# Score operands of 64 rows per head and row-tiled score products in a four-layer attention and expert kernel

## What was changed

Each head has its own 64 rows in both operands: 6 blocks of 8, then a mask row and two rows for the maximum, and key rows of -1 against those two. A key operand's slice now holds a pair of heads, so `scores` and `scores_t` work on a pair at a time, as two products with `tile_position` (0, 0) and (64, 0) into two PSUM banks. The keys' buffers are three, of half the size each, preset to -1 by `minus` on GpSimd; buffer 0 serves layers 0 and 3, 1 layers 1 and 4, 2 layer 2. Layer 0's keys are computed with tokens on the rows, cut in three parts there, turned by TensorE and copied into place; no DRAM store and load is left for them, and no DMA of special or mask rows. Layers 1 to 3 still go through DRAM, all their loads being issued by SyncE. The expert weights have 11 slots for 10, and the plan's leads and durations were set anew.

```diff
-SPECIAL = 112
-MASKED, ALL = SPECIAL + 1, SPECIAL + 5
+UNMASKED, MASKED, ALL = DH * BLOCKS, DH * BLOCKS + 1, DH * BLOCKS + 3
+KEY_BUFFER = (0, 1, 2, 0, 1)
-SLOTS = 10
+SLOTS = 11
...
-        KOPS = sb("KOPS", [P, 2, HEADS, SK], BF16)
+        KOPS = sb("KOPS", [P, 3, NP, SK], BF16)
-        HK = sb("HK", [P, NT, HEADS, HALF], BF16)
+        HK = sb("HK", [P, KT, HEADS, HALF], BF16)
...
+            def half(m, n): return slice(HALF * m, HALF * m + n)
+            def minus(n, i):                                             # pool
+                x = HK[:, i, :, :]... if n == 0 else KOPS[:, n, 2 * i:2 * i + 2, :]...
+                if n:
+                    pool.wait_ge(*done("maxima", 0, 0, 0))
+                pool.memset(x.bitcast(F32), MINUS_ONES).then_inc(*ends("minus"))
+            def first_k_high(i):                                         # act
+                copy(HK[:, 2 * i:2 * i + 2, :, DH * x:DH * y]..., in_two(bank("first_keys", i), y - x))
+            def first_k_rest(i):                                         # dve
+                tt(KREST..., bank("first_keys", i)..., first_part(i, K_HI[0]), ALU.subtract)
+            def first_k_mid(i):                                          # act
+                copy(HK[:, 2 * i:2 * i + 2, :, DH * x:DH * y]..., in_two(KREST[...], y - x))
+            def first_k_low(i):                                          # dve
+                tt(first_part(i, K_LO[0]), KREST..., first_part(i, K_MID[0]), ALU.subtract)
+            def first_copied(kind, i):                                   # act for i = 0, 2; dve for 1, 3
+                copy(KOPS[:, 0, 2 * i:2 * i + 2, :], bank("first_key_rows", i, dt=BF16)...)
...
+            def first_keys():
+                pe.wait_ge(*loaded("ctx"))
+                pe.wait_ge(*done("natural", "k", 0))
+                for k in range(KT):
+                    ins = pe.matmul(bank("first_keys", k // 2)[:, tile(k % 2)], CTX[:, tile(k)], query_weights(5), start=True, stop=True)
+            def first_key_rows(i):
+                for j in range(2):
+                    for k in range(KT):
+                        p = 2 * i + j
+                        ins = pe.transpose(bank("first_key_rows", i, dt=BF16)[:, tile(KT * j + k)],
+                                           HK[:, k, 2 * p:2 * p + 2, :].rearrange("k m c -> k (m c)"), IDB[:, :])
...
-            def scores(a, t, h):
-                pe.matmul(bank("scores", a, t, h)[:, 0:n], QOP[0:MASKED, h // 2, tile(t)], KOPS[0:MASKED, a % 2, h, 0:n],
-                          start=True, stop=True).then_inc(*ends("scores"))
+            def scores(a, t, p):
+                n, rows = keys_in(a), UNMASKED if a else MASKED
+                for m in range(2):
+                    ins = pe.matmul(bank("score", a, t, 2 * p + m)[:, 0:n], QOP[half(m, rows), p, tile(t)], KOPS[half(m, rows), KEY_BUFFER[a], p, 0:n],
+                                    start=True, stop=True, tile_position=(HALF * m, 0))
+                ins.then_inc(*ends("scores"))
...
                 for k, (x, q0) in enumerate(places_):
                     for m, o in enumerate(heads):
-                        ins = pe.matmul(o[:, x:x + P - q0], KOPS[0:ALL, a % 2, 2 * p + m, tile(k)], QOP[0:ALL, p, t * P + q0:(t + 1) * P],
-                                        start=a != 2 and k == 0 and (a < 4 or m == 0), stop=True, skip_group_check=True)
+                        ins = pe.matmul(o[:, x:x + P - q0], KOPS[half(m, ALL), KEY_BUFFER[a], p, tile(k)], QOP[half(m, ALL), p, t * P + q0:(t + 1) * P],
+                                        start=a != 2 and k == 0, stop=True, skip_group_check=True, tile_position=(HALF * m, 0))
```

More of the change, by code:

```diff
@@ L143 @@
 ON = {
-    "pe": "warm fill keys values turn project query_rows scores shift_rows scores_t sums rows cols out forward_turn route up down "
+    "pe": "warm fill first_keys first_key_rows keys values turn project query_rows scores shift_rows scores_t sums rows cols out forward_turn route up down "
           "gates_turn gates_bias conv_turn conv own_keys own_key_rows own_values own_back",
-    "act": "act_load k_place_act loaded kept high placed_a shifted exps summed c_kept forward_kept act gates_kept k_high k_mid v_kept table "
+    "act": "act_load loaded first_k_high first_k_mid first_k_copied_a kept high placed_a shifted exps summed c_kept forward_kept act gates_kept k_high k_mid v_kept table "
            "padded convolved own_k_high own_k_copied_a own_v_kept",
-    "dve": "warm_data wide_d root_scale stats scale rest mid low placed_v maxima recip divide added scaled inputs gates h weigh second k_rest k_masked "
-           "k_low mask_row specials spread own_part own own_k_rest own_k_mid own_k_low own_k_copied_v own_rows left left_own affine done",
-    "pool": "zeros identity identity_b wide root parts biased exponentials forward_bias ones numbers fixed stairs unseen own_bias left_bias "
+    "dve": "warm_data root_scale first_k_mask first_k_rest first_k_low first_k_copied_v stats scale rest mid low placed_v maxima recip divide added scaled inputs gates h weigh second k_rest k_masked "
+           "k_low spread own_part own own_k_rest own_k_mid own_k_low own_k_copied_v own_rows left left_own affine done",
+    "pool": "zeros minus unmask identity identity_b root parts biased exponentials forward_bias ones numbers fixed stairs unseen own_bias left_bias "
             "border natural",
-    "sp": "load expert k_store k_place k_special k_mask k_no_mask store",
+    "sp": "load expert k_store k_place store",
 }
@@ L158 @@
 LEAD = {
[L159 to L165, removed]
+        "divide": 43.0, ("down", 0, 1): -1.6, ("down", 1, 0): -3.8, ("down", 1, 1): -35.0, ("down", 2, 1): -10.7,
+        ("down", 3, 0): -24.5, "exps": -33.5, "forward_turn": 5.0, "kept": 22.0, "keys": -51.2, "maxima": -24.9, "out": 12.8,
+        "own_key_rows": 11.5, ("project", 2, 0): 14.0, ("project", 4, 0): -37.0, ("query_rows", 1, 0): -1.8, "recip": 8.4,
+        ("scores", 3, 1): 9.9, ("scores_t", 0, 0): 3.6, ("scores_t", 1, 0): 6.4, ("scores_t", 2, 1): 5.7,
+        ("scores_t", 3, 1): 22.6, "shift_rows": 12.3, ("sums", 1, 1): -20.0, ("up", 0, 0): -15.5, ("up", 1, 0): -4.8,
+        ("up", 2, 0): -10.9,
 }
@@ L197, in order @@
     def order(self):
-        left, then = {}, {x: [] for x in self.us}
+        left, then, tiled = {}, {x: [] for x in self.us}, False
         for step, after in self.after.items():
@@ L254, in order @@
                 emptied[tenant] = [x for x in dict.fromkeys(x for b in mine for x in emptied_by[b]) if ENGINE[x[0]] != "pe"]
+            if e == "pe" and tiled != (step[0] in ("scores", "scores_t")):
+                begin, tiled = begin + SWITCH, not tiled
             begun[step], ended[step] = begin, begin + self.us[step]
@@ L325, in plan @@
     last = None
-    for name, lag in (("ctx", 4.2), ("x", 3.3), ("wq0", 3.6), ("cols", 3.8), ("mask0", 3.0)):
+    for name, lag in (("ctx", 4.2), ("x", 3.3), ("wq0", 3.6), ("cols", 3.8), ("mask0", 3.5)):
         add(("load", name), us=0.47, lag=lag, behind=[last], rank=50.0)
@@ L350, in plan @@
     add(("loaded",), ("root_scale",), us=1.5, rank=3.0)
[L351 to L354, removed]
+    for i in range(4):
+        add(("minus", 0, i), us=0.5, rank=26.0)
+    for n in (1, 2):
+        for i in range(4):
+            add(("minus", n, i), ("maxima", 0, 0, 0), us=0.5)
     add(("zeros", "queries"), us=0.95, rank=25.0)
@@ L362, in plan @@
     add(("fixed",), us=0.1)
-    add(("specials",), ("identity",), us=1.3)
-    add(("mask_row",), load("mask0"), us=0.42)
+    for t in range(NT):
+        add(("unmask", t), ("shift_rows", 0, t, 1), us=0.2)
     for a in range(5):
         add(("natural", "q", a), weights(a, "q"), us=0.42)
-    add(("natural", "k", 4), weights(4, "k"), us=0.42)
+    add(("natural", "k", 0), weights(0, "k"), us=0.42, rank=5.0)
+    add(("natural", "k", 4), weights(4, "k"), ("first_keys",), us=0.42)
     for what, a in [("q", a) for a in BIASED_Q] + [("k", 4)]:
         add(("spread", what, a), load("cols"), ("identity",), us=0.26, behind=[("maxima", 0, 1, 15)] if a > 1 else ())
[L370 to L373, removed]
     add(("stairs",), ("exps", 0, 0, 0), us=1.6)
@@ L383, in plan @@
             ("scores", 0, 0, 0) if i < 2 else None, us=0.5, lag=5.5)
-    for a in range(4):
-        add(("keys", a), load("ctx"), weights(a, "k"), us=0.88, takes=[("keys", a)], behind=() if a else [("warm",)])
+    add(("first_keys",), load("ctx"), ("natural", "k", 0), us=0.88, takes=[("first_keys", i) for i in range(2)], behind=[("warm",)], rank=5.0)
+    add(("first_k_mask",), load("mask0"), *[("minus", 0, i) for i in range(4)], us=0.15)
+    for i in range(2):
+        add(("first_k_high", i), ("first_keys",), *[("minus", 0, n) for n in range(4)], us=copy(768), rank=5.0)
+        add(("first_k_rest", i), ("first_k_high", i), us=vector(256), empties=("first_keys", i), rank=5.0)
```

(65 more changed lines are left out.)

230 lines of the change are left out of this document (107 added, 123 removed).

## The program it belongs to

```python
# B=4 batch entries, 256 queries, 512 keys, width 128, 16 heads of 8
def attention(x, ctx, Wq, Wk, Wv, Wo, mask):          # layers 0 to 3: keys and values from ctx
    q, k, v = heads(x @ Wq), heads(ctx @ Wk), heads(ctx @ Wv)
    s = einsum('bhqd,bhkd->bhqk', q, k) / sqrt(8)
    s = where(mask, s, -inf)                          # layer 0: a key mask; 1: stairs, keys//4 <= query
    p = softmax(s)                                    # 2: scores zeroed by one mask, -inf by another
    return einsum('bhqk,bhkd->bhqd', p, v).merged @ Wo
def experts(x, router, W1, W2):                       # 8 experts, top 2; widths 512, 352, 256, 512
    g = gates(top2(x @ router))
    return sum(g[:, e] * (act(x @ W1[e]) @ W2[e]) for e in range(8))
# four layers of attention + experts, each with a residual and a layer norm;
# the last block has a convolution and an attention of its own over 256 keys ahead of its experts
```

## The kernel as it stood

| | us |
|---|---|
| median of 3 runs | 302.38 (301.66 to 302.95) |
| profiled execution, its own time | 301.59 |
| its span on the slowest core (core 2) | 299.8 |
| spans of all cores | 297.3 to 299.8 |
| granted TensorE clock, by core | 0.959 to 0.981 |
| PE busy | 273.1 (91%) |
| DVE busy | 193.3 (64%) |
| ACT busy | 160.7 (54%) |
| POOL busy | 57.8 (19%) |
| chain that ended last | PE 68%, DVE 9%, issue 9%, ACT 4%, DMA 3% |

### One profiled run, no edit

One profiled execution on the slowest core, in us unless ns is written; L12 is line 12 of the kernel. 1 busy time (PEld: TensorE's weight loads), 2 busy tenths in 40 slices (PEclk: granted clock), 3 DMA queues, 4 the chain that ended last, 5 costly groups with the idle time before them and its releaser, 6 DMA issues.

```text
span 299.8 us, 8293 instructions; the slowest of 8 cores (297.3 to 299.8 us)
## 1 busy us (share of the span) xinstructions
PE 273.1 (91%) x3173; PEld 217.4 (73%) x3178; DVE 193.3 (64%) x617; ACT 160.7 (54%) x323; POOL 57.8 (19%) x133
## 2 busy tenths in 40 slices
PE   8847999999999799999999999999889987877993
PEld 3412778899998568999997667999556765553793
DVE  8608886777478795456897872787899433843123
ACT  2310679866756468624346757433367852471461
POOL 8106301412104604002201000441110001010200
PEclk9997799999999999999999999999999998996899
DMA  3476966876575500500256000002820000000000
GB/s 86 118 104 197 253 191 161 296 162 175 125 220 183 167 2 2 102 8 2 86 155 217 2 3 2 3 0 90 261 75 2 2 2 0 2 1 2 0 2 9
DMA packets 14928, 26.01 MB, mean 87 GB/s; under 512 B 2297, under 2 KB 10026, under 8 KB 14890
## 3 DMA queue, kind: packets, MB, share of 16 engines
q1 hardware_dynamic: 14254, 25.03, 29.6%
q10 hardware_dynamic: 636, 0.46, 1.0%
HBM read 22.10 MB, written 3.21 MB: 84 GB/s over the span
## 4 chain that ended last, share of the span: by engine, by line
PE 68%; DVE 9%; issue 9%; ACT 4%; DMA 3%; POOL 3%; SPq 2%; POOLq 0%; DVEq 0%; ACTq 0%
PE PS L1590 16%; PE PS L1601 10%; PE PS L1538 10%; PE PS L1518 9%; PE PS L1492 7%; DVE NM L1199 4%; PE PS L1418 2%; PE PS L1514 2%; DMA KOPS<-k_rows 2%; PE PS L1465 2%; ACT PT L1023 2%; PE PS L1547 1%; DMA k_rows<-KPARTS 1%; POOL NEG2T L906 1%; DVE KOPS L844 1%
## 5 line engine op out<-in xcount | busy, mean ns | idle before, releaser
L1023 ACT ACTIVATE PT<-PS 128x1024 f32<-128x1024 f32 (+2 forms) x72 | 64.9, 943 | 14.7 <-PE PS L1518 12.5
L1199 DVE TENSOR_REDUCE NM<-PS 128x1 f32<-128x512 f32 (+1 forms) x96 | 56.1, 639 | 15.8 <-PE PS L1492 15.5
L1601 PE MATMUL PS<-W,H 128*128 128x128 f32 (+1 forms) x352 | 50.8, 278 | 0.0
L1590 PE MATMUL PS<-XNT,W 128*128 128x128 f32 (+1 forms) x384 | 49.6, 276 | 0.5 <-ACT XNT L974 0.5
L1492 PE MATMUL PS<-KOPS,QOP 113*128 113x512 bf16 (+1 forms) x144 | 44.7, 388 | 4.8 <-DMA KOPS<-k_rows 4.5
L1590 PEld LDWEIGHTS PS<-XNT,W 128*128 128x128 f32 (+1 forms) x384 | 45.7, 187 | 1.5 <-issue 1.4
L1601 PEld LDWEIGHTS PS<-W,H 128*128 128x128 f32 (+1 forms) x352 | 45.4, 191 | 1.2
L1518 PEld LDWEIGHTS PS<-QOP,KOPS 117*128 117x128 bf16 x544 | 34.0, 99 | 13.1 <-ACT QOP L974 3.0
L1518 PE MATMUL PS<-QOP,KOPS 117*128 117x128 bf16 (+3 forms) x544 | 40.4, 220 | 1.7 <-ACT QOP L974 0.8
L1047 ACT ACTIVATE H<-PS,C 128x128 f32<-128x128 f32 x96 | 28.8, 366 | 15.4 <-PE PS L1601 8.8
L1538 PE MATMUL PS<-PT,V 128*32 128x128 f32 (+3 forms) x1088 | 35.9, 271 | 0.6 <-ACT PT L1023 0.5
(11 more groups left out here) (187 smaller groups left out, 329.0 us busy)
## 6 DMA issues: line engine op xcount, KB each, us to landing
W<-in_we SPq DMA_DIRECT2D x16, 512.0 KB, 4.3
W<-in_we SPq DMA_DIRECT2D x8, 544.0 KB, 4.7
W<-in_we SPq DMA_DIRECT2D x8, 384.0 KB, 3.9
k_rows<-KPARTS SPq DMA_DIRECT2D x8, 192.0 KB, 4.1
KOPS<-k_rows SPq DMA_DIRECT2D x7, 192.0 KB
k_rows<-KPARTS SPq DMA_DIRECT2D x8, 128.0 KB, 4.3
WA<-in_wattn SPq DMA_DIRECT2D x4, 256.0 KB, 8.1
KOPS<-k_rows SPq DMA_DIRECT2D x7, 128.0 KB
```

The source lines that it names most:

```text
L1023: act.activation(o, x, ACT.Exp, scale=SCALE).then_inc(*ends("exps"))
L1199: dve.tensor_reduce(m, x, AX.X, ALU.max).then_inc(*ends("maxima"))
L1590: ins = pe.matmul(o[0:z, tile(2 * i + j)], W[:, wslot(l, e), w:w + z], x, start=True, stop=True)
L1601: ins = pe.matmul(bank("y", l, t, e)[:, 0:P], H[0:z, v % 4, j, :], W[0:z, wslot(l, e), w:w + P], start=(c == 0), stop=(c == last_chunk(l)) ...
```

## Forecast, written ahead of the run

It took the late first score product, behind a DRAM store and load, and later TensorE, the fullest engine, as bounds. 302.4 - 6.5 (head) - 2 (clock) - 6 (products) gave about 288 us, range 279 to 297.

## Measured

The kernel now needs 2.8% less time.

| | before | after |
|---|---|---|
| median, us (lowest to highest) | 302.66 (301.66 to 303.05) | 294.06 (292.22 to 294.53) |
| ratio after / before, 95% interval | | 0.9718 (0.9691 to 0.9745) |
| profiled execution, its own time / its span | 301.59 / 299.8 | 294.53 / 292.7 |
| spans of all cores | 297.3 to 299.8 | 286.9 to 292.7 |
| granted clock, by core | 0.959 to 0.981 | 0.956 to 0.973 |

The kernel is 8.6 us faster; 14.4 were forecast. In the new kernel L1518 is `scores`, L1538 `scores_t`, L1558 `sums`, L1610 and L1621 the expert products, L1201 and L1198 `maxima`, L1489 the turns of queries and maxima, L1420 the idle products.

What follows compares the result with a forecast made beforehand.

Steps and rivals of the forecast that it cites:

- The head: Start of the first attention: first score product at about 15 us, 8 us earlier, 1.5 given back by VectorE delays; 6.5 gained.
- The clock: First attention stage, clock 0.90 after the wait for keys: without that wait perhaps 2 us come back.
- The row tiles run side by side: Score products: if the two row tiles run side by side, 144 score products lose 15 us.
- The row tiles free 19 us of TensorE work: Products: 15 us from scores, 8 credited of 30 from 544 short products, 4 charged; 6 of the 19 counted.
- the charge for changes of tiling: Expert stages: 4 us charged against the TensorE work saved.
- VectorE's maxima stand close behind TensorE in the attention stages: Attention stages: because of VectorE's maxima, only 6 us of the 19 us less TensorE work are counted.
- The way to the other side: Row tiles not concurrent, drains adding some 10 us between expert products, head's gain lost to late weights: 305 us; slower 0.06.

## Looking back

### Why the kernel is 8.6 us faster, and not 14.4

The main cause of the gain is the earlier start of the first attention. The first layer's keys no longer go through DRAM, and the first score product starts at 14.1 us instead of 22.9 on the slowest cores, 8.0 us earlier on the mean of all cores. With the way through DRAM put back, row tiles kept, the kernel took 302.8 us: ratio to the kernel before 1.0015 (0.998 to 1.0049). With the row tiles alone replaced by whole-array products, early keys kept, it took 297.2 us. So the gain is 5.6 us for the early keys with what else came with the change (layout, three key buffers, 11 weight slots, a new order), and 3.1 us for the row tiles on top.

Where each kernel stands against the kernel before, by the mean of the eight cores of one profiled execution (us ahead; a minus sign is behind):

| at | changed kernel | whole-array products, early keys | row tiles, keys through DRAM |
|---|---|---|---|
| first score product | 8.0 | 7.5 | 0.7 |
| start of the first expert stage | 8.6 | 6.8 | 0.5 |
| end of the first expert stage | 7.2 | 5.8 | -0.3 |
| end of the second attention stage | 6.3 | 5.3 | -1.4 |
| end of the third expert stage | 5.9 | 3.5 | -2.6 |
| end | 8.6 | 3.8 | -1.0 |

The second column shows what the rest of the change costs: 7.5 us are gained at the first score product, and 3.7 of them are lost behind it. The difference of the first two columns is the row tiles: 4.8 us at the end (3.1 us in the medians of the slowest core, which lies 2.4 us above the cores' mean with row tiles and 1.3 without). It also tells why the kernel with row tiles but without early keys is no faster than the kernel before: it pays the same rest of the change, and what the row tiles bring goes into that. It would stand 1.1 us ahead if the parts simply added up; it stands 1.0 behind. The other 2 us stay open; its order of products differs too.

Point by point:

- *The head, 6.5 us gained: a start 8 us earlier, 1.5 given back.* The mechanism was right, and the start came as estimated, 8.0 us earlier on the cores' mean. Putting the way through DRAM back cost 8.7 us.
- *The clock, 2 us back in the first attention stage.* The clock came: it was 0.86 to 0.93 by core and is 0.95 to 1.00. The 2 us did not. With early keys and whole-array products this stage had clock 1.00 on all cores and took 34.2 us on their mean, against 33.5 before at 0.90; TensorE now works 13 idle products in it that it did not before. Head and clock together put that kernel 6.8 us ahead at the first expert stage, where 8.5 were forecast. With row tiles the second attention stage then lost clock: it fell to 0.77 to 0.87 where it had been 0.94 to 1.00, and in the profiled executions that stage went from 26.3 us to 28.9 on the slowest cores, from 27.0 to 27.9 on the mean. Nine idle products in that stage's 2.3 us gap raised its clock and took 1.0 us off it on the cores' mean, yet the kernel stayed at 293.6 us, as a later stretch grew by 1.1 us at a lower clock.
- *The row tiles run side by side.* Right: a pair's two products end in 0.39 us, as one did before; four heads' scores take 0.54 to 0.60 us up to the next start instead of 0.86, sixteen transposed products 0.62 instead of 1.06.
- *The row tiles free 19 us of TensorE work: 15 of scores and 8 of transposed scores, less 4 us for changes of tiling in the expert stages; 6 us of it arrive.* The step that failed here is the charge for changes of tiling. Each product counted up to the next one's start, from the first score product to the last experts, on the mean of the cores of the whole-array and the changed kernel: the scores take 10.6 us less and the transposed scores 9.4, so 20.0 where 23 were forecast; but the products between them take 9.7 us more, where 4 were charged. In the expert stages it is 2.2 us more, which eats the 2.1 us that the pairs save there. The rest, 7.5 us, is in the attention stages, which were charged nothing; part of that is the lower clock, but in the third attention stage, at clock 1.00 in both, it is about 2 us more against 3.8 saved. Between two blocks of expert products, pairs saved 0.45 us of score products and lengthened the expert products behind them by 0.40 us. Of the 10.3 us that were really freed, 4.8 reached the end on the cores' mean and 3.1 in the metric.
- *What the rest of the change costs: no term.* The forecast put it at nothing. With whole-array products it is 3.0 us, from 6.8 us ahead at the first expert stage to 3.8 at the end. Which part of it (the new order, the layout, the buffers, the slots) makes it stays open; none was tried alone.
- *VectorE's maxima stand close behind TensorE in the attention stages, so little arrives.* The runs do not bear this reason out. With maxima over half of the keys, 29 us less VectorE work in the two largest groups, the changed kernel gained only 2.6 us and the kernel before 3.6, and the difference between them stayed at 8.1 us. No run here shows one engine that bounds these stages. The rest of the freed time turns into waits of TensorE, 5.5 us more on the cores' mean; in the fourth attention stage of core 0 its idle time is 31.4 - 29.3 = 2.1 us with whole-array products and 29.0 - 24.8 = 4.2 us with row tiles.
- *The way to the other side: no concurrency, a drain at each change with 10 us more between expert products, and a late wait for weights.* The first did not come. The price of the changes is real, but 2.2 us between expert products. A wait behind a weight load came on one core, 1.87 us long; taking it away changed nothing (294.5 us). With both products of a pair on one row tile the kernel took 326.6 us, 29 us more than with whole-array products in the same order. On the cores' mean of the profiled executions it is 22.3 us; 6.1 of it are in the three expert stages and the third attention stage, where both kernels had clock 1.00, and 16.5 in the other attention stages, at 0.93, 0.74 and 0.88 against 1.00, 0.95 and 0.97. So most of it came with the lower clock.

In sum, on the cores' mean: head and clock brought 6.8 us for 8.5, the row tiles 4.8 for 6, and the rest of the change took 3.0 us where nothing was set against it. All three came out lower than forecast; none made up for another.

The Trainium skill says in "TensorEngine Tiling (Array Packing)", Key Properties, that a change of tiling mode drains the engine. The 0.20 us by which expert products grow behind a pair agree with it. No run here separates the drain from other costs of such a change.

### What to carry to other kernels

Count the visits before halving a product by row tiles: between fp32 whole-array products a lone pair saves 0.12 us and two pairs together 0.33, and either pays about 0.20; so tile where many small products stand together, and leave lone ones whole or bring them together. Charge the changes in every stage in which row-tiled and whole-array products alternate. A wait at the very start, where nothing else can run, was worth its full length at the end (7.3 us later at the first score product, 8.7 in the kernel's time); time freed on the fullest engine in mid-kernel is worth a part of it, here about half (10.3 us freed, 4.8 at the end on the cores' mean). Give what else comes with a change a term of its own. A wait in the profile of one core may be that core's alone: look at the other cores before mending it.

### What the runs showed of the hardware that was not expected

TensorE kept the lower clock although it was never idle. Windows of two cores of one execution of the kernel with both products on one row tile, over 418 products each; first core 2, then core 0:

```profile
26.00:64.40 38.40, 38.40 (x418) 25.91 (x415) 16.71 (x40) 20.39 (x29) 5.01 (x16) 0.61 0.58 169
26.00:50.70 24.70, 24.70 (x418) 17.66 (x414) 16.79 (x41) 20.05 (x29) 5.33 (x17) 1.00 0.75 214
```

Core 2 was busy for all of 38.4 us at a mean clock of 0.61, so for most of it at 1.2 GHz. Core 0 did the same number of products of the same order in 24.7 us at full clock. In the 10.4 us ahead of the fall core 2 was busy 10.1 us and had clock 1.00, core 0 9.8 us and 1.00. So neither the products nor the busy share alone tells which core falls; the changed kernel was granted 0.95 to 1.00 in this stage. The mean clock of all cores of the profiled executions goes with the kind of product: 0.980 to 0.993 with whole-array products, 0.956 to 0.973 with pairs on two row tiles, 0.907 to 0.958 with pairs on one row tile. In all three the order of the instructions is the same. The Trainium skill says in "TensorE: Matmul & The Clock Gate", What's actually happening, that the clock follows how busy the engine has been; here the busy share alone does not tell it, and 64-row products seem to hold the clock less well than 112-row ones. Whether it is the rows, or the short stops at changes of tiling that the records do not show as idle, no run here tells apart.
